# Transposes moved from TensorE to the DMA engines, ternary output weights made a stage later, and SiLU written with tanh, in an eight-core attention-and-FFN layer

**Profiler page.** One profiled execution on the slowest core, in us unless ns is written; L12 is line 12 of the kernel. 1 busy time (PEld: TensorE's weight loads), 2 busy tenths in 40 slices (PEclk: granted clock), 3 DMA queues, 4 the chain that ended last, 5 costly groups with the idle time before them and its releaser, 6 DMA issues.

```text
span 4796.2 us, 72018 instructions; the slowest of 8 cores (4777.8 to 4796.2 us)
## 1 busy us (share of the span) xinstructions
PE 4672.2 (97%) x22568; PEld 2140.9 (45%) x22568; DVE 2961.2 (62%) x3926; ACT 2474.2 (52%) x3829; POOL 500.8 (10%) x938
## 2 busy tenths in 40 slices
PE   8999999999999999999999999999999999999999
PEld 4444444444444444444444444444444434444444
DVE  4555444555434565556767877778777777777355
ACT  3444434444322333336777777555677777765211
POOL 2222222122210000000000000000000000000100
PEclk9999999999999999999999999999999999999999
DMA  8788998888975222224222323333222232223686
GB/s 276 231 251 251 243 262 258 260 249 250 254 213 178 102 102 102 84 80 159 92 93 97 105 90 114 109 107 120 97 93 97 93 102 82 86 94 104 212 262 217
DMA packets 333208, 751.59 MB, mean 157 GB/s; under 512 B 93216, under 2 KB 187680, under 8 KB 320032
## 3 DMA queue, kind: packets, MB, share of 16 engines
q0 software_dynamic: 133632, 423.68, 28.5%
q1 hardware_dynamic: 199200, 323.22, 21.3%
HBM read 444.81 MB, written 121.63 MB: 118 GB/s over the span
## 4 chain that ended last, share of the span: by engine, by line
PE 45%; ACT 4%; issue 2%; DVEq 1%; DVE 1%; DMA 1%; ACTq 0%; POOLq 0%
PE ps L833 14%; PE ps L971 9%; PE ps L842 8%; PE ps L986 8%; PE ps L1331 5%; ACT b_p L1025 2%; DVEq L1046 1%; ACT L857 1%; ACT b_sil L856 1%; DMA wre<-wdn 1%; ACT L852 0%; DVE b_acc L1050 0%; ACTq L1016 0%; PE ps L993 0%; DVEq L1058 0%
## 5 line engine op out<-in xcount | busy, mean ns | idle before, releaser
L1050 DVE TENSOR_TENSOR b_acc<-b_acc,b_p 128x1024 f32<-128x1024 f32 x960 | 1176.2, 1225 | 493.2 <-ACT b_p L1025 436.1
L1025 ACT ACTIVATE b_p<-ps 128x1024 bf16<-128x1024 f32 x1088 | 1099.9, 1022 | 645.2 <-PE ps L971 547.2
L365 PE MATMUL ps<-h,f_wr 128*128 128x512 bf16 x4096 | 903.6, 379 | 1.6 <-ACT h L400 1.6
L971 PE MATMUL ps<-h 128*128 128x512 bf16 x2176 | 648.2, 379 | 41.9 <-ACT b_p L1025 28.4
L986 PE MATMUL ps<-b_p,h 128*128 128x512 bf16 x2176 | 648.9, 380 | 11.0 <-DVE b_yst L892 9.6
L365 PEld LDWEIGHTS ps<-h,f_wr 128*128 128x128 bf16 x4096 | 399.9, 98 | 473.3 <-issue 1.8
L833 PE MATMUL ps<-xo,b_wr 128*128 128x512 bf16 x2336 | 584.1, 380 | 4.5 <-DVE fus L866 4.5
L381 PE MATMUL ps<-fus,f_wr 128*128 128x512 bf16 x2048 | 454.0, 380 | 0.0
L833 PE MATMUL ps<-xo,wre 128*128 128x512 bf16 x1760 | 440.8, 381 | 5.0 <-issue 2.9
L833 PEld LDWEIGHTS ps<-xo,b_wr 128*128 128x128 bf16 x2336 | 228.8, 98 | 283.1 <-issue 10.0
L971 PEld LDWEIGHTS ps<-h 128*128 128x128 bf16 x2176 | 204.9, 98 | 327.7 <-issue 100.9
(11 more groups left out here) (107 smaller groups left out, 5010.1 us busy)
## 6 DMA issues: line engine op xcount, KB each, us to landing
f_wr<-wgu POOLq DMA_DIRECT2D x256, 512.0 KB, 6.7
b_wr<-wgu POOLq DMA_DIRECT2D x146, 512.0 KB, 3.6
f_wr<-wdn POOLq DMA_DIRECT2D x128, 512.0 KB, 6.6
f_xt<-xb SPq DMA_DIRECT2D x62, 1024.0 KB, 7.5
wre<-wgu POOLq DMA_DIRECT2D x110, 512.0 KB, 3.7
b_wr<-wdn POOLq DMA_DIRECT2D x73, 512.0 KB, 3.6
scr_X<-f_xs SPq DMA_DIRECT2D x56, 512.0 KB, 6.1
wre<-wdn POOLq DMA_DIRECT2D x55, 512.0 KB, 3.6
```

The source lines that it names most:

```text
L365: ins = t_.matmul(bank(b0 + half), wr[u % NR][:, c], x[:, :, c, :], start=(c == 0), stop=(c == 15))
L971: ins = t_.matmul(spair[n % 2][:, 512 * i:512 * (i + 1)], kb[:, 128 * kt:128 * (kt + 1)], qb[:, m, :], start=True, stop=True)
L1025: s.activation(prb[:, a % NP].rearrange("p i h q -> p (i h q)"), spair[n % 2], AF.Exp).then_inc(s_act, 1)
L1050: v.tensor_tensor(acc[:], acc[:], flat(a), ALU.add).then_inc(s_add, 1)
```

**Timings so far.**

- Time, median of 3: 4,798.49 us (4,796.36 to 4,800.45)
- Profiled execution: 4,797.76 us, span of its slowest core 4,796.2 us
- TensorE (PE): busy 4,672.2 us, 97%
- VectorE (DVE): busy 2,961.2 us, 62%
- ScalarE (ACT): busy 2,474.2 us, 52%
- GpSimd (POOL): busy 500.8 us, 10%
- TensorE's granted clock: 0.995 to 0.997 of full speed on all cores
- DMA: 751.59 MB, 157 GB/s on average

**Task.**

```python
xn = layernorm(x)                                  # x: 2 x 8192 x 2048, f32
# attention branch: ternary weights, groups of 128 along the inputs
scale = clip(mean(abs(wg)), 1e-8); q = clip(round(wg / scale), -1, 1); w = q * scale
qkv = xn @ w_qkv.T                                 # 16 query heads, 4 K/V heads of 128
q, k = rope(rms_norm(q)) * gain, rope(rms_norm(k))
y = causal_softmax(q @ k.T / sqrt(128)) @ v
s = rms_norm(y) @ ternary(w_proj).T
# FFN branch: int8 weights, 2048 -> 8192 -> 2048
g = silu((silu(xn @ w_gate * s_gate) * (xn @ w_up * s_up)) @ w_down * s_down)
out = x + s * g
```

**Modification.** Three parts. (1) LayerNorm results are stored to `scr_X` unturned and turned by DMA on the way back into SBUF; K and Q are turned by DMA from SBUF to SBUF; only the first four blocks are still turned on TensorE. (2) The 64 ternary blocks of the output projection are made in the K/V/Q stage, with one block per three units, the K/V/Q stage using 7 instead of 6 banks of PSUM for its units. (3) In the attention stage SiLU(s x) is computed as 0.5 s x (1 + tanh(0.5 s x)), with tanh from a table that also has exp; a second VectorE operation per block makes the product, and the bank is free only after it. Besides, the rope table is halved.

The diff, cut to its core:

```diff
+QP = [(c, b) for b in (4, 5, 0, 1, 2, 3) for c in range(16)]
+Q_AT = {4 + (15 * q) // 8: q for q in range(NQP)}
+XO1_AT = {28 + 4 * j: j for j in range(4)}
+XA0_AT = {130 + 4 * j: j for j in range(4)}
+PP = [(c, b) for c in range(16) for b in range(4)]
# _phase_f
             def x_store(n):
-                sync.wait_ge(s_lev, 2 * n + 2)
-                out = E["scr_X"][LN[n][0]].rearrange("p (c t) -> p c t", c=16)
...
+                sync.wait_ge(s_norm, n + 1)
+                sync.dma_start(E["scr_X"][LN[n][0]], xn[n % 4][:]).then_inc(s_xn[n % 4], 16)
...
+                    sync.dma_start_transpose(xo[1][:, j], E["scr_X"][4 * (4 + j)]).then_inc(s_ot, 16)
...
+                    sync.dma_start_transpose(xo[0][:, j], E["scr_X"][j]).then_inc(s_xa, 16)
...
             def background(k):
-                if k - 2 in LN_AT:
-                    ln_tr(LN_AT[k - 2], 0)
-                if k - 3 in LN_AT:
-                    ln_tr(LN_AT[k - 3], 1)
                 if k in Q_AT:
                     q_sum(Q_AT[k])
# _phase_a, sync
+            def x_tile(i, j):
+                if i >= 2 and j == 0:
+                    sync.wait_ge(s_un, 12 * (i - 1))
+                sync.dma_start_transpose(xa[i % 2][:, j], E["scr_X"][4 * i + j]).then_inc(s_xa[i % 2], 16)
...
+            def turned(e):
+                kind, i, p = units[roped[e]]
+                sync.wait_ge(s_ro, e + 1)
+                if p == 0 and i >= 2:
+                    sync.wait_ge((s_kst if kind == "K" else s_qst)[i % 2], 16 * (i // 2))
+                dst = kst[i % 2][:, :, 128 * p:128 * (p + 1)] if kind == "K" else \
+                    qst[i % 2][:, p, :].rearrange("p (h q) -> p h q", h=4)
+                sync.dma_start_transpose(dst, ro[e % 4][:].rearrange("p h d -> p (h d)")).then_inc(s_te[e % 4], 16)
...
             for i in range(16):
+                turned(8 * i)
+                if i >= 1:
+                    sync.wait_ge(s_te[0], 16 * (2 * i + 1))
+                    for j in range(1, 4):
+                        sync.wait_ge(s_te[j], 16 * 2 * i)
+                    sync.dma_start(E["scr_Q"][:, :, i - 1, :].rearrange("g p x -> p g x"),
+                                   qst[(i - 1) % 2][:]).then_inc(s_qst[(i - 1) % 2], 16)
+                for j in range(4):
+                    if j > 0:
+                        turned(8 * i + j)
+                    if 2 <= i + 1 < 16:
+                        x_tile(i + 1, j)
+                if 2 <= i + 1 < 16:
+                    rope_load(i + 1)
                 sync.wait_ge(s_vc, 4 * (i + 1))
                 sync.dma_start(E["scr_V"]...).then_inc(s_vst[i % 2], 16)
+                turned(8 * i + 4)
+                sync.wait_ge(s_te[0], 16 * (2 * i + 2))
+                for j in range(1, 4):
+                    sync.wait_ge(s_te[j], 16 * (2 * i + 1))
                 sync.dma_start(E["scr_K"]...).then_inc(s_kst[i % 2], 16)
+                for e in range(8 * i + 5, 8 * i + 8):
+                    turned(e)
+                if 8 <= i < 12:
+                    sync.dma_start_transpose(E["xo"][:, i - 8], E["scr_X"][4 * i]).then_inc(E["s_xo"], 16)
# _phase_a, gpsimd
+            for q in range(NQP, NQP + len(PP)):
+                p_store(q)
+                if q + 2 < NQP + len(PP):
+                    p_load(q + 2)
# _phase_a, tensor
-                if n >= 3 and n - 3 in e_of:
-                    tr(e_of[n - 3])
+                if n % 3 == 2:
+                    q = NQP + n // 3
+                    t_.wait_ge(s_ab, q + 1)
+                    t_.wait_ge(s_sc, q)
+                    t_.matmul(qs, E["oneb"][:], ab[q % 2][:], start=True, stop=True).then_inc(s_qs, 1)
# _phase_a, scalar
             for n, (kind, i, p) in enumerate(units):
+                if n % 3 == 1:
+                    p_sign(NQP + n // 3)
# _phase_a, vector
                 if e >= 4:
-                    v.wait_ge(s_tr, e - 3)
+                    v.wait_ge(s_te[e % 4], 16 * (e // 4))
...
+            def p_tern(q):
+                v.wait_ge(s_qs, q + 1)
+                v.tensor_scalar(scb[:], qs, 1.0 / 128.0, BF16_1EM8, ALU.mult, ALU.max).then_inc(s_sc, 1)
+                if q >= NQP + 2:
+                    v.wait_ge(s_ps[q % 2], 16 * ((q - NQP) // 2))
+                w = wt[q % 2][:]
+                v.drain()
+                v.scalar_tensor_tensor(w, scb[:], 257.0 / 512.0, ab[q % 2][:], ALU.mult, ALU.is_lt)
+                v.drain()
+                v.tensor_tensor(w, w, scb[:], ALU.mult)
+                v.wait_ge(s_sgn, q + 1)
+                v.drain()
+                v.tensor_tensor(w, w, sgn[q % 2][:], ALU.mult).then_inc(s_wt, 1)
+
+            for n in range(len(units)):
+                if n in e_of:
+                    rope(e_of[n])
+                if n % 3 == 2:
+                    p_tern(NQP + n // 3)
# _phase_b
-            s.preload_act_table_set(TAB_SILU)
+            tables(TAB_EXP)
...
-            s.activation(sil[:], fps[0], AF.Silu, scale=E["sgu"][:, r // 2:r // 2 + 1]).then_inc(s_sil, 1)
-            s.preload_act_table_set(TAB_LOG)
+            s.activation(sil[:], fps[0], AF.Tanh, scale=sgh[:, r // 2:r // 2 + 1]).then_inc(s_sil, 1)
...
+            if r % 2 == 0:
+                v.wait_ge(s_sil, 64 * t + o + 1)
+                v.scalar_tensor_tensor(sil[:], sil[:], 1.0, fps[0], ALU.add, ALU.mult).then_inc(s_gat, 1)
+            else:
+                v.drain()
+                v.scalar_tensor_tensor(fus[:, o], fps[1], sug[:, o:o + 1], sil[:], ALU.mult, ALU.mult
+                                       ).then_inc(s_fus, 1)
```

More of the change, by code:

```diff
@@ L153, in _phase_f @@
     xin = [xt[0][:], xt[1][:], xpro[:, 0:2048], xpro[:, 2048:4096]]
-    xn = [fsb(f"f_xn{i}", [128, D], BF16) for i in range(2)]
-    xs = [fsb(f"f_xs{i}", [128, 16, 128], BF16) for i in range(2)]
+    xn = [fsb(f"f_xn{i}", [128, D], BF16) for i in range(4)]
     bst = fsb("f_bst", [128, 4, 6], F32)
@@ L167, in _phase_f @@
     qs = bank(7)
-    def tp(grp):
-        b = grp % 4 if grp < 2 * NPRO else 6
-        return bank(b).bitcast(BF16)
+    tp = lambda grp: bank(grp % 4).bitcast(BF16)
     s_cld, s_cms = sem("s_cld"), sem("s_cms")
@@ L177, in _phase_f @@
     s_lt, s_lev = sem("f_s_lt"), sem("f_s_lev")
-    s_xs = [sem("f_s_xs0"), sem("f_s_xs1")]
-    s_xst = sem("f_s_xst")
+    s_xn = [sem(f"f_s_xn{i}") for i in range(4)]
+    s_ot = sem("f_s_ot")
     s_w = [sem(f"f_s_w{i}") for i in range(NR)]
@@ L188, in _phase_f @@
     s_xa, s_wq = sem("a_s_xa0"), [sem(f"a_s_wq{i}") for i in range(6)]
[L189 to L196, removed]
+    E.update(f_xn=s_xn, f_ws=s_ws, f_dst=s_dst, s_xa0=s_xa, s_wq=s_wq, s_q=(s_wb, s_ab, s_sgn, s_qs, s_sc, s_wt))
     with nc.Block() as blk:
@@ L268, in _ @@
                     n_ws[q % 2] += 1
+                if k in XO1_AT:
+                    j = XO1_AT[k]
+                    if j == 0:
+                        for par in range(4):
+                            sync.wait_ge(s_xn[par], 16 * n_xn[par])
+                    sync.dma_start_transpose(xo[1][:, j], E["scr_X"][4 * (4 + j)]).then_inc(s_ot, 16)
+                if k in XA0_AT:
+                    j = XA0_AT[k]
+                    if j == 0:
+                        for par in range(4):
+                            sync.wait_ge(s_xn[par], 16 * n_xn[par])
+                        sync.wait_ge(s_wf, 128)
+                    sync.dma_start_transpose(xo[0][:, j], E["scr_X"][j]).then_inc(s_xa, 16)
                 if k == 120:
-                    sync.wait_ge(s_xst, 16 * 8)
                     for par in range(2):
-                        sync.wait_ge(s_xs[par], 16 * n_xs[par])
                         sync.wait_ge(s_ws[par], 16 * n_ws[par])
-                    sync.wait_ge(s_wf, 128)
-                    sync.dma_start(E["h0"][:].rearrange("p (t f) -> p t f", t=4),
-                                   E["scr_X"][0:4].rearrange("t p f -> p t f")).then_inc(s_xa, 16)
                     sync.dma_start(E["h2"][:].rearrange("p (c o) -> p c o", c=16),
@@ L300, in q_load @@
             def q_load(q):
-                kind, c, b = QP[q]
-                src = E["wqkvT"] if kind == 0 else E["wpT"]
+                c, b = QP[q]
                 if q >= 2:
                     g.wait_ge(s_wt, q - 1)
-                g.dma_start(wb[q % 2][:], src[c][:, 512 * b:512 * (b + 1)]).then_inc(s_wb[q % 2], 16)
+                g.dma_start(wb[q % 2][:], E["wqkvT"][c][:, 512 * b:512 * (b + 1)]).then_inc(s_wb[q % 2], 16)
             w_load(0)
@@ L329, in ln_tr @@
                     col = 128 * (8 * half + c)
-                    ins = t_.transpose(tp(grp)[:, 128 * c:128 * (c + 1)], xn[n % 2][:, col:col + 128],
+                    ins = t_.transpose(tp(grp)[:, 128 * c:128 * (c + 1)], xn[n % 4][:, col:col + 128],
                                        E["idb"][:])
@@ L352, in _ @@
                 x = xo[t]
-                t_.wait_ge(s_lev, 8 * (t + 1))
+                if t == 0:
+                    t_.wait_ge(s_lev, 8)
+                else:
```

(155 more changed lines are left out.)

97 lines of the change are left out of this document (35 added, 62 removed).

**Forecast.** TensorE was taken to bound the first FFN and K/V/Q stages. From 4,798 us, less 100 for transposes and 20 in attention, plus 10 for bursts, came 4,688, given as 4,690 us, 8 times in 10 between 4,645 and 4,800.

**Effect.** The edit saved 2.6% of the run time.

The changed kernel takes 4,671.5 to 4,673.9 us against 4,796.4 to 4,800.5 us before; the ratio is 0.9738 (95% interval 0.971 to 0.9766). All times and stretches in this text are of cores whose granted clock was not lowered against their neighbours'.

A forecast was written before the change was run, and what follows sets the result against it.

The forecast's parts named there:

- TensorE's queue bounds the first two stages: First FFN and K/V/Q stages: TensorE busy 398.48 of 400 and 350 of 350 us, so whatever leaves its queue shortens the run.
- The transposes at 100 us: 960 LayerNorm and 512 K/Q transposes leaving TensorE: 100 us saved, taken between 125 us by their rows and 79 us.
- The low bound: Transposes in the first two stages: at a quarter of a matmul, 0.054 us each, or 79 us for 1,472.
- The attention stage at 20 us: Attention stage: net 20 us gained from fewer table loads, with TensorE's scores having waited 28.4 us for ScalarE.
- The second VectorE operation, counted at 95 us: Attention stage: one more VectorE operation per block, near 745 ns, 128 times, about 95 us on an engine with room.
- The K/V/Q stage at 10 us of new waits: K/V/Q stage: VectorE's work should fit, but bursts at the Q units may cost TensorE 10 us in all.
- the 33 that were feared: K/V/Q stage: VectorE busy some 33 of a chunk's 42 us with the ternary blocks added, which should fit.
- The strongest way to the other side: K/V/Q stage: DMA transposes needing 53 us a chunk, not 43, make it 160 us longer, about 4,880 us; slower: chance 0.21.

**Why the prediction was right, and which terms were off.**

The prediction was 4,690 us: 4,798 less 100 for transposes, less 20 in the attention stage, plus 10 for bursts in the K/V/Q stage. 4,671.5 to 4,673.9 us were measured. The main cause of the gain is twofold. TensorE's full queue lost work in the first FFN stage, which got 82 us shorter (52 us of it transposes, as putting them back alone showed), and ScalarE's table loads no longer hold up TensorE in the attention stage, which got 49 us shorter (putting them back alone cost 55 us). The K/V/Q stage gained nothing in the end: on the slowest core it grew by 7 us.

By the rows, the parts are -81 us for all transposes, -14 for waits that went with the first stage's, -49 for the attention stage and +21 for new waits around the K/V/Q stage, together -123 us, against the -110 that were predicted (the sums for the output weights only moved from one stage to the next). The transposes were priced 19 us too high, the attention stage 29 us and the new waits 11 us too low, and the 14 us were not counted. These errors largely cancel, so it is in part luck that the sum came within some 16 us; that the gain comes through TensorE's full queue is not.

**TensorE's queue bounds the first two stages: right.** The prediction read from a full TensorE that whatever leaves its queue shortens the run. In the first FFN stage TensorE was busy for 398.5 of 400 us before and for all 400 after the change, with 2,061 and 1,855 instructions. With 960 transposes of a constant put back alone, 52 us of the stage's 82 came back. The rest is the 64 sums that moved to the next stage, 64 x 0.216 = 13.8 us, and waits of 11.5 us for a sum's input and 2.4 us for a normalized block, which stood in this stage before and are gone: 52 + 13.8 + 13.9 = 80 us. These are the two rows of TensorE's waits in that stage of the kernel before (us in total, times, longest us):

```profile
PE ps L338 <- ACT f_ab L407: 11.5, 4, 6.4
PE ps L330 <- DVE f_xn L469: 2.4, 1, 2.4
```

On the other cores, where these waits were 1 to 10 us, the stage got 67 to 80 us shorter, and the same sum comes within 6 us of it. That they would go was not foreseen; why they went (the sums now stand 15/8 slots apart instead of 7/6) was not tried by itself. In the K/V/Q stage no transposes were put back; there the shorter chunk, 42.3 us instead of 43.2, is what shows the gain, 14 us over 16 chunks: 28 us of transposes less 14 us of sums.

**The transposes at 100 us: too much.** The prediction took the middle between the transposes' busy time (125 us) and a quarter of a matmul each (79 us). From start to start eight take 0.44 us and four 0.22 us, 55 ns each, so 960 and 512 of them are 53 and 28 us, together 81 us. The low bound was the price. The busy time counts the pipeline's length of a batch, which the next matmul overlaps:

```profile
502.14 0.61 PE L330 MATMUL ps<-idb,f_xn 128*128 128x128 bf16 x8
502.59 0.38 PE L338 MATMUL ps<-f_ab,oneb 128*128 128x512 bf16 x1
502.81 7.07 PE L381 MATMUL ps<-fus,f_wr 128*128 128x512 bf16 x32
```

In these rows of TensorE's timeline in the kernel before (start us, us) the batch is 0.61 us long, but the next matmul starts 0.45 us after it.

**The attention stage at 20 us: less than half.** It got 49 us shorter, and with the 256 table loads put back and all else of the change kept it took 55 us longer again. The price was read from the row that has TensorE's scores waiting 28.4 us for the exp, as if nothing else of ScalarE's time were on the path. The same scores also waited 8.0 us for a reciprocal, and most of the rest doesn't show in the matmuls' waits at all, but in those of the weight loads (PEld) ahead of them. These are TensorE's rows of the attention stage, first two of the kernel before and then one of the changed one (us in total, times, longest us):

```profile
PE ps L971 <- ACT b_rd L1015: 8.0, 6, 1.4
...
PEld ps L971 <- issue: 100.9, 130, 2.3
```

```profile
PEld ps L1032 <- issue: 6.1, 19, 0.8
```

Before, 130 weight loads came late, where a wait was put down to the exp for 59 matmuls: a matmul's modelled end covers the first 0.16 us of a delay (it is 0.38 us long, while the next may start after 0.22 us). An estimate from these rows: 28.4 + 8.0 us, and up to 130 x 0.16 = 21 us that don't show, less 8.5 us of new waits (below), give 49 us, as measured. The weight loads' 100.9 us is too large the other way, since some of a load's idle time is there in any case; the stage itself is the measure. The Trainium skill, in Perfetto Trace Analysis, Tensor Engine Instruction (MATMUL, LD_WEIGHTS), says that a matmul's end in a profile is computed and not observed; this trace is in keeping with it, with matmuls 0.38 us long whose starts lie 0.22 us apart. On ScalarE's side, after the loads were put back the exp started 3.3 us after the one before had ended, two loads of 1.28 us and the tanh of 0.69 us between them, where a step is 1.94 us long. The Trainium skill, in ScalarE: Activation LUTs, What ACT_TABLE_LOAD costs, gives 1,283 ns for a load, which the rows show, and a drain of some 1,380 ns beside it, which they do not: the tanh started 1.29 us after the load had.

The second VectorE operation, counted at 95 us on an engine with room, took 87 us. TensorE waited 8.5 us more for VectorE's products than before (12.5 and 2.5 us for the two, 6.5 us for the one).

**The K/V/Q stage at 10 us of new waits: the sign was right, the place was not.** The prediction counted 10 us here, for bursts of VectorE at the Q units, beside the stage's share of the transposes (28 us by their measured price) and the sums, which only move (13.8 us). In the steady stretch TensorE had no wait at all: VectorE was busy for 219.8 of 300 us, 31 us a chunk, under the 33 that were feared. The new waits are at the two ends, 34.4 us against 13.8 us before (the 15.0, 11.6, 4.8 and 3.0 us there; before, 6.1 us for weights, 4.8 us for VectorE's copies at the end and 2.9 us before the next stage). So -28 + 14 + 21 = +7 us, as measured. TensorE's waits of the kernel before in this stage:

```profile
PE ps L644 <- DMA fus<-scr_W: 6.1, 3, 2.6
PE ps L628 <- DVE a_qst L711: 4.8, 2, 3.1
PE ps L833 <- issue: 2.9, 1, 2.9
```

At the start SyncE's queue, which issues these DMAs, runs in order, and the DMA engines are full: their share is 0.96 to 1.24 in each 10 us from 1,390 to 1,440 us. In the changed kernel (start us, us, queue, line, operation):

```profile
1382.28 29.26 SPq L581 DMA_DIRECT2D fus<-scr_W  x4
1411.58 11.34 SPq L578 DMA_DIRECT2D a_rp<-rope  x1
1422.97 16.73 SPq L573 DMA_TRANSPOSE a_xa<-scr_X  x4
1439.81 5.01 SPq L601 DMA_TRANSPOSE a_kst<-a_ro  x4
```

The first K unit was ready at 1,389 us, and its transpose was issued at 1,440 us, behind 8 MB of weights, a rope table and four tiles. VectorE has four buffers for rotated units and stood 23.0 us for the fifth; the ternary block behind it held up TensorE for 11.6 us. With the ternary work left out, TensorE waited 8.5 us for the tiles themselves instead; with the tiles loaded untransposed, their issue took 2.3 us instead of 15.7 (same core), and the wait was 4.1 us.

At the end the last Q units go through VectorE, DMA transposes and a store, with the last ternary block among them, before the next stage starts. TensorE stood 15.0 us, or 10.1 instead of 14.9 us (both on core 0) with the ternary work left out; how the rest divides was not tried. The kernel before took 9.1 us from its last unit to the next stage's first matmul, with three batches of transposes among them.

**The strongest way to the other side did not come, but the room was small.** It was that 3 MB of transposes a chunk would bind the K/V/Q stage, if they took 53 us instead of fitting in 43; no row stood behind the 53 us. The DMA share rose from 0.27 to 0.86, 36 us of a chunk's 42, so little room was left, though TensorE never waited for it in the steady stretch. With the tiles loaded plainly, the share was 0.68: by this estimate turning them takes 0.18 of a chunk's 42 us, about 7.5 us of all 16 engines for 2 MB, beyond the plain load. The Trainium skill, in Advanced Engine Details and Errata, X-Bar Transpose (TRN2), has transposing DMAs as fast as plain ones; the trace does not agree.

**What to carry to other kernels.**

Where TensorE's queue is full, price what leaves it from start to start in the timeline and not by its busy time, and look at the weight loads' waits beside the matmuls': short delays hide under a matmul's modelled end. A table load on a half-idle engine still costs when two of them and the function between them are longer than the step that the next exp has. Work moved to DMA is paid at a stage's ends, where the queue runs in order behind large loads and where the next stage waits for the last units to be turned and stored; so look there first, and at the DMA share before more is moved.

**What the hardware showed that was not expected.**

A transposing DMA takes more of the DMA engines than a plain one of the same size: at 149 GB/s the share was 0.86 with the tiles turned and 0.68 without. It also holds up the queue that issues it: four tiles of 512 KB took 15.7 us to issue turned and 2.3 us plain, at the same place of the kernel on the same core. After TensorE had stood 11.6 us its granted clock was at 0.50, the lower of its two levels (1.2 GHz), for the window from 1,440 to 1,450 us; the first 48 matmuls took 13.31 us where 48 take 10.52 us at the full clock, so that wait cost about 2.8 us more than its length. After the 15.0 us before the attention stage 48 took 12.99 us.
